# The closing of the sync engine: which transfer is issued first

### What does this kernel compute?

```python
xn = _layernorm(x, axis=-1)
s = _L0_attn_ref(xn, ...)          # wavelets and linear attention
g = _silu(_L0_ffn_ref(xn, ...))    # three-layer network
x = x + s * g
xn = _layernorm(x, axis=-1)
s = _L1_attn_ref(xn, ...)          # selective state space scan, then a network
g = _silu(_L1_ffn_ref(xn, ...))    # 8 experts, 2 chosen
x = x + s * g
```

### What does the change do?

In the sync engine's `closing`, the residual of the last half row is issued before the second set of weights, with the wait that belongs to it.

```diff
             def closing(b):
 
+                load_residual(b, 1, wave)
                 load_tail(b)
-                load_residual(b, 1, wave)
                 store_out(b, 0)
                 store_out(b, 1)
```

### What did one profiled run look like?

How to read it: one execution, slowest core, us unless ns; L and a number is a source line. 1 busy time by engine, 2 the same in 40 slices (tenths; PEclk the granted TensorE clock), 3 DMA queues, 4 the chain that set the end, 5 groups by cost and what they waited for, 6 DMA issues and landing times. The chain is left out here.

```text
span 1700.2 us, 16571 instructions
## 1 busy us (share of the span) xinstructions
PE 1432.0 (84%) x5296; PEld 617.8 (36%) x5296; DVE 1366.9 (80%) x1819; ACT 1101.1 (65%) x1548; POOL 946.9 (56%) x611
## 2 busy tenths in 40 slices
PE   4899689768998898877999799877899879667887
PEld 1444244223443344422443334432344324222333
DVE  2775987979688996779969896697978989289983
ACT  3548864678657974558657786467765886366665
POOL 2133580586518754278625776148750976429847
PEclk9999999999999998989999999899999989778999
DMA  7010002010100101001020001001020000200000
GB/s 176 34 37 25 1 29 84 1 38 26 74 13 0 62 1 75 37 1 38 26 87 1 24 39 51 36 26 38 1 99 13 1 13 0 112 0 1 0 1 25
DMA packets 12583, 57.14 MB, mean 34 GB/s; under 512 B 1978, under 2 KB 2002, under 8 KB 8530
## 3 DMA queue, kind: packets, MB, share of 16 engines
q1 hardware_dynamic: 11682, 49.79, 8.0%
q0 software_dynamic: 816, 6.30, 1.7%
HBM read 53.98 MB, written 7.36 MB: 36 GB/s over the span
## 5 line engine op out<-in xcount | busy, mean ns | idle before, releaser
L751 POOL TENSOR_TENSOR gx<-gx,sy 128x1024 f32<-128x1024 f32 x120 | 288.5, 2404 | 56.1 <-DVE sy L2212 50.9
L892 ACT ACT_TABLE_LOAD x225 | 288.7, 1283 | 33.9 <-DVE g1p L1981 10.6
L775 POOL TENSOR_TENSOR gate<-gate,lin 128x512 f32<-128x512 f32 x112 | 143.3, 1291 | 231.5 <-DVE lin L2332 226.5
L1481 PE MATMUL psf<-g1p,h2w 128*128 128x512 f16 x768 | 177.4, 381 | 0.0
L1091 ACT ACTIVATE da<-delta,aneg 128x512 f32<-128x512 f32 x256 | 166.5, 710 | 7.4 <-POOL so L756 3.3
L2178 DVE TENSOR_TENSOR psu<-so,psu 128x1024 f32<-128x1024 f32 x128 | 156.6, 1223 | 10.3 <-PE psu L1598 8.8
L729 POOL TENSOR_TENSOR g2p<-tf,g2p 128x512 fp32r<-128x512 f32 x64 | 83.8, 1316 | 140.7 <-ACT g2p L982 140.7
L2195 DVE TENSOR_TENSOR_SCAN st<-da,carry,psu 128x512 f32<-128x512 f32 x128 | 156.7, 1266 | 1.7
L2195 DVE TENSOR_TENSOR_SCAN st<-da,psu 128x512 f32<-128x512 f32 x128 | 149.1, 1206 | 5.5 <-ACT carry L1106 3.6
L780 POOL TENSOR_TENSOR ap<-gate,ap 128x512 f16<-128x512 f32 x116 | 137.5, 1197 | 26.6 <-ACT ap L1187 26.6
L2212 DVE TENSOR_TENSOR sy<-st,psu 128x1024 f32<-128x1024 f32 x99 | 120.4, 1216 | 11.1 <-issue 8.4
(11 more groups left out here) (347 smaller groups left out, 3010.6 us busy)
## 6 DMA issues: line engine op xcount, KB each, us to landing
mw<-in_mlp_w SPq DMA_DIRECT2D x6, 2048.0 KB, 8.0
wf<-in_wf SPq DMA_DIRECT2D x7, 1024.0 KB, 6.2
mw<-in_mlp_w SPq DMA_DIRECT2D x6, 1024.0 KB, 10.1
xn<-in_x SPq DMA_DIRECT2D x8, 512.0 KB, 5.5
xr<-in_x SPq DMA_DIRECT2D x8, 512.0 KB, 3.6
out<-outc SPq DMA_DIRECT2D x8, 512.0 KB, 3.5
spill<-kept SPq DMA_DIRECT2D x3, 1030.0 KB, 4.0
back<-spill SPq DMA_DIRECT2D x3, 1030.0 KB, 4.9
```

The lines of the kernel that those rows point to most:

```text
L751: pool.tensor_tensor(out, chunk(gx, c), sy[:, n % 2], ALU.add).then_inc(y_acc.sem, 1)
L775: pool.tensor_tensor(gate[:, r % NG], gate[:, r % NG], lin_at(b, r)[:], ALU.mult)\
L892: act.preload_act_table_set(name)
L1481: last = pe.matmul(banks[m], w[:, t, cols], src[:, half, t], start=(t == 0 and half == 0), stop=(t == KF - 1 and half == 1))
```

### How long did it take before?

| what | value |
|---|---|
| time, median of 3 runs | 1700.67 us (1700.05 to 1700.88) |
| the profiled execution's own time | 1701.96 us |
| its span in the profile | 1700.2 us |
| TensorE busy | 1432.0 us, 84% of the span |
| VectorE busy | 1366.9 us, 80% |
| ScalarE busy | 1101.1 us, 65% |
| GpSimd busy | 946.9 us, 56% |
| mean share of the span in which DMA engines moved data | 8.0% for the sync engine's queue |

### What happened to the run time?

Run time stayed within half a per cent, down by 0.4%.

The kernel after the change took 1694.99 us (median of 14 runs, 1692.4 to 1700.51), against 1701.92 us for the kernel before in as many runs (1700.05 to 1704.12). The ratio is 0.996, with a 95% interval of 0.9952 to 0.9968, which is 5.4 to 8.2 us of 1701.92 us. The forecast direction came; the time lies 0.8 us above the top of the predicted range, 1694.2 us.

What follows compares the result with a forecast made beforehand. The prediction took the kernel, where the change acts, to be bound by one transfer, the last half row's residual. Its sum was 1700.67 - 8.6 = 1692.1 us; it predicted 1692.2 us, range 1690.4 to 1694.2 us.

Steps and rivals of the forecast that it cites:

- The cause of the gain: Closing, last half row: the residual, issued behind three weight transfers, lands in about 3.6 us instead of 12.2 us.
- The prediction's way to no gain: Closing transfers ignore issue order: residual lands near 1482.2 us, time 1701.9 us; chances within 0.2% 0.05, slower 0.02.
- the forecast 1.1 us: Before the first expert matmul: weights through at 1482.2 us, wanted at 1483.3 us, so not binding or well under 1 us.
- the rest of the closing then moves forward as a block: After the residual's add: everything to the end comes earlier by the add's 8.6 us, giving 1692.1 us.
- the base: Whole kernel before the change: 1700.67 us, from which the forecast subtracted 8.6 us.
- the predicted 8.6 us: GpSimd's add of the last half row's residual: starts near 1472.35 instead of 1481.00 us, 8.6 us earlier.

### Why the prediction missed its range

**The cause of the gain was right.** The prediction had it that the last half row's residual, issued behind 4 MB of weights, was the one thing the closing waited for, and that it would land in about 3.6 us once it was issued first. It does: its landing fell from 12.2 us to 3.6 us, GpSimd's wait for it from 9.96 to 1.37 us, and the add of the residual, counted from ScalarE's start on the gate, comes 8.60 us earlier (13.65 us before, 5.05 us after). This is the main cause of the measured gain. With the same later start of all transfers, but the weights ahead of the residual again, the add fell back to 14.82 us after the gate and the kernel took 1704.38 us, where the kernel before took 1703.3 us and the changed one 1695.1 us in the runs beside it. The prediction's way to no gain, that the transfers share the engines and the residual lands only with the last weights, did not come: the last weights landed 12.2 us after their issue, the residual after 3.6 us.

The Trainium skill, DMA: Bandwidth & Descriptors, Queues, rings and completion order, says that each DMA engine takes its descriptors in the order of its ring, while completion may differ. By that rule, a half megabyte behind four waits for them; the trace agrees, 12.2 us behind and 3.6 us ahead.

**The weights did not bind, as predicted, but the margin was thinner than the forecast 1.1 us.** They landed at 1482.1 us and the first expert matmul started at 1483.30 us, both within 0.1 us of the forecast, partly by luck, as the gate came 0.42 us earlier in this trace and both stood later behind it by about as much. What needs them first, though, is that matmul's weight load, which started 0.85 us ahead of it, at 1482.45 us: 0.3 us after the landing. The idle time of 0.52 us before this load is no wait for them: with the expert weights issued ahead of the others they had landed 3.7 us before the load, the idle time was 0.52 us still, and the stretch from the add to the state's first input, the head of the half row, took 39.04 us instead of 38.87 us.

**The step that failed: "the rest of the closing then moves forward as a block".** Of the 8.60 us at the add, the two traces, before and after, keep 7.98 us at the end of the span. The head of the half row, from the add to the first state input, took 37.51 us before and 38.87 us after; later 0.74 us came back. The instructions are the same. What differs is TensorE's clock: over the 24 us from the first mean matmul it was granted 0.77 before and 0.72 after, and the four variance matmuls took 3.06 us instead of 2.58 us. The 0.74 us that came back is for the most part of the same kind: the four mean matmuls of the last norm took 3.58 us before and 2.38 us after, 1.2 us gained, once the expert matmuls just ahead of them had lost 0.56 us (1.33 us before, 1.89 us after). Over all seven traces of this study a lower clock goes with a longer head: 33.82 us at 1.00, 35.54 at 0.93, 37.51 at 0.77, and 38.87 to 39.04 at 0.67 to 0.73. That the clock sets the length of this head is shown by matmuls added only to fill TensorE's gaps: clock 1.00, the head 33.82 us, and the kernel at 1690.52 us against 1695.1 us without them. The Trainium skill, TensorE: Matmul & The Clock Gate, What's actually happening, says that "the default state is throttled, and activity releases the throttle"; the run with the added matmuls agrees, since only activity was added. The lower clock is not the new order's doing: the old order with the later start had 0.73 and 38.91 us. Why the kernel before had 0.77 stays open. There is one trace of it, and it cannot tell whether its 37.51 us is usual, or whether the later start of the transfers, which all four traces at 38.87 to 39.04 us share, has a part in it. The sum took the stretch's length before as fixed.

**The step that cost most in the time itself: the base.** The sum was taken from 1700.67 us, the median of three runs. Fourteen runs of the same kernel, those three among them, had a median of 1701.92 us, 1.25 us above; the profiled execution before, at 1701.96 us, had hinted at it. From that base the same sum gives 1701.92 - 8.6 = 1693.3 us, inside the range. The forecast of 1692.2 us is 2.8 us under the measured 1694.99 us: 1.25 us are the base, 0.6 us the block that did not move whole (8.6 against 7.98), and about 1 us is the difference between the traced gain of 7.98 us and the 6.93 us between the medians. Runs of one kernel spread by more than that (4.1 us before, 8.1 us after, of 14 runs each). What made that 1 us is not settled: the interval of 5.4 to 8.2 us holds 7.98 and not the predicted 8.6, while five later runs of the changed kernel were 8.2 us faster by the medians, with an interval of 7.3 to 11.6 us that holds both. The range ended 2.0 us above the forecast, and these three terms came to 2.8 us.

### What carries over to other kernels?

A queue that issues in order is part of the critical path: where a small transfer that the next stage waits for stands behind a large one that is wanted later, put it first, and check that the large one's own deadline still holds. Such a gain is worth what the add (or any first consumer) moves by, less what the stretch behind it does with another clock; where TensorE is idle between short bursts, take the length of that stretch from several traces. And a gain of half a per cent is forecast from many runs of the kernel before, or with a range as wide as their spread.

### What did the runs show of the hardware?

After the change, the clock's time below its upper level cost the head of the last half row (from the add of the residual to the state's first input) 5.05 of 38.87 us: 32 matmuls whose results nobody reads, put into TensorE's gaps, took that off, though not one of the head's own instructions was changed. From the gate to the end 4.06 us of it were kept.

The point at which the change begins is itself not fixed. The gate, ScalarE's instruction behind which the residual may be fetched, came between 1464.14 us and 1470.64 us in seven profiled runs of kernels that are the same up to there. Part of this is there near the start: the first residual was issued at 110.06 us in the one with the earliest gate, and between 111.72 and 114.33 us in the others. From the gate to the end, on the other hand, two traces of the changed kernel repeated to 0.09 us (224.87 and 224.96 us).
